# Attention with experts: GpSimd's splitting of the second and third chunk of expert weights in a group is placed at other steps

## The edit

Where a group has a second chunk, its halves are split in steps 25 and 27 in place of 17 and 19; where it has a third, its halves are split in steps 31 and 33 in place of 27 and 29. The first chunk, the loads of the chunks (`CHUNK_STEPS`) and the sendings (`SEND_STEPS`) stay where they are, and so does the amount of work.

```diff
-SPLIT_STEPS = [[13, 15], [17, 19], [27, 29]]
+SPLIT_STEPS = [[13, 15], [25, 27], [31, 33]]
 CHUNK_STEPS = [2, 3, 20]
 BUILD_STEP = 6
```

## The computation

```python
def attn(x, w_qkv, w_o):                       # x: (4, 2048, 256), already normalised
    q, k, v = split(heads(x @ w_qkv), 3)       # 16 heads of 16
    scores = einsum('...hqd,...hkd->...hqk', q, k) / np.sqrt(d_model)
    scores = where(causal, scores, -1e30)
    return merge(einsum('...hqk,...hkd->...qhd', softmax(scores), v)) @ w_o

def ffn(x, gate_w, gate_up_proj, down_proj):   # 8 experts, 256 -> 2 x 256 -> 256
    weight, index = top_k(softmax(x @ gate_w.T), 2)      # normalised to a sum of 1
    gate, up = split(x @ gate_up_proj[e], 2)
    return sum over the two experts e of weight * ((silu(gate) * up) @ down_proj[e])

x = x + attn(layernorm(x), ...) + ffn(layernorm(x), ...)
```

## Baseline

| | before |
|---|---|
| time, median of 3 runs | 1988.03 us (1987.31 to 1989.78) |
| the profiled execution's own time, its span | 1988.26 us, 1986.5 us |
| busy: TensorE, VectorE, ScalarE, GpSimd | 95%, 80%, 78%, 39% |
| TensorE's mean granted clock in the span | 0.974 |

### One profiled run, no edit

How to read it: one execution, slowest core, us unless ns; L and a number is a source line. 1 busy time by engine, 2 the same in 40 slices (tenths; PEclk the granted TensorE clock), 3 DMA queues, 4 the chain that set the end, 5 groups by cost and what they waited for, 6 DMA issues and landing times. The chain is left out here.

```text
span 1986.5 us, 54989 instructions
## 1 busy us (share of the span) xinstructions
PE 1881.1 (95%) x20992; PEld 935.0 (47%) x20992; DVE 1587.8 (80%) x1890; ACT 1540.1 (78%) x3280; POOL 779.4 (39%) x1138
## 2 busy tenths in 40 slices
PE   5997799999999999999999999799999979999997
PEld 3554233334334333333433333688888853333333
DVE  7775899999999999999999999444444339999984
ACT  4664288899899989999999899555555659999984
POOL 4443122131635445254362745233333444335340
PEclk9998599999999999999999999999999979999998
DMA  5886335220441404314143241656665434636242
GB/s 179 253 256 170 67 131 169 108 42 16 117 91 58 106 32 112 83 63 98 35 116 77 82 100 48 195 159 199 195 191 163 121 89 144 156 97 165 79 129 85
DMA packets 166297, 237.08 MB, mean 119 GB/s; under 512 B 22361, under 2 KB 120934, under 8 KB 166052
## 3 DMA queue, kind: packets, MB, share of 16 engines
q1 hardware_dynamic: 147508, 180.56, 35.1%
q0 software_dynamic: 12960, 33.71, 4.7%
q10 hardware_dynamic: 5584, 19.42, 2.5%
HBM read 131.09 MB, written 103.56 MB: 118 GB/s over the span
## 5 line engine op out<-in xcount | busy, mean ns | idle before, releaser
L1631 ACT ACTIVATE prob<-pS 128x512 f32<-128x512 f32 (+3 forms) x2560 | 1175.9, 537 | 133.5 <-PE pS L1700 111.8
L1430 DVE TENSOR_REDUCE part_max<-pM 128x2 f32<-128x1024 f32 (+1 forms) x1024 | 1151.0, 1186 | 74.0 <-PE pM L1672 52.0
L1717 PE MATMUL pO<-prob,v_op 128*32 128x128 f32 (+3 forms) x9344 | 678.0, 377 | 8.4 <-POOL prob L1374 6.7
L1700 PE MATMUL pS<-q_op,k_op 50*128 50x512 f16 (+3 forms) x2560 | 646.1, 354 | 3.1 <-ACT prob L1631 1.6
L1672 PE MATMUL pM<-k_op,q_op 48*128 48x512 f16 (+3 forms) x2560 | 555.5, 359 | 33.6 <-DVE part_max L1430 14.9
L1700 PEld LDWEIGHTS pS<-q_op,k_op 50*128 50x128 f16 x2560 | 185.0, 93 | 443.1 <-ACT prob L1631 376.2
L1374 POOL TENSOR_SCALAR_AFFINE_SELECT prob<-prob 128x512 f32<-128x512 f32 x256 | 162.6, 637 | 443.3 <-ACT prob L1631 442.2
L1717 PEld LDWEIGHTS pO<-prob,v_op 128*32 128x32 f32 x9344 | 197.9, 108 | 283.8 <-issue 202.1
L2041 PE MATMUL pGU<-xgT,v_low 128*128 128x256 f16 x1704 | 199.4, 274 | 2.4 <-ACT xgT L1947 2.4
L1672 PEld LDWEIGHTS pM<-k_op,q_op 48*128 48x128 f16 x2560 | 137.5, 94 | 109.9 <-DVE part_max L1430 56.5
L2041 PEld LDWEIGHTS pGU<-xgT,v_low 128*128 x1704 | 165.3, 98 | 32.1 <-issue 6.1
(11 more groups left out here) (178 smaller groups left out, 1435.6 us busy)
## 6 DMA issues: line engine op xcount, KB each, us to landing
slot_d<-clear ACTq DMA_DIRECT2D x36, 516.0 KB, 2.7
split_d<-parts SPq DMA_DIRECT2D x64, 256.0 KB, 2.6
rows<-xn_d SPq DMA_DIRECT2D x64, 256.0 KB
v_low<-y_d SPq DMA_DIRECT2D x32, 512.0 KB, 6.7
q_op<-split_d SPq DMA_DIRECT2D x96, 128.0 KB, 4.6
k_op<-split_d SPq DMA_DIRECT2D x96, 128.0 KB, 7.5
rows<-slot_d SPq DMA_DIRECT2D x36, 258.0 KB
xg<-slot_d SPq DMA_DIRECT2D x35, 258.0 KB, 2.9
```

The source lines that it names most:

```text
L1430: nc.vector.tensor_reduce(part_max[c % 2][:, :, pairs[0], qt % QT, slot], pM[bank][:, :, 0:w], AX.X, ALU.max).then_inc(bank_read[bank], 1)
L1631: nc.scalar.activation(prob[s % RING][:, h, w0:CH], pS[score_bank(GH * s + h)][:, w0:CH], ACT.Exp, scale=kappa).then_inc(exp_done, 1)
L1700: nc.tensor.matmul(pS[score_bank(GH * s + h)][:, w0:CH], k_op[u][rows, i, kt * P:(kt + 1) * P], q_op[u][rows, i, c * CH + w0:(c + 1) * CH] ...
L1717: last = nc.tensor.matmul(pO[h * VW:(h + 1) * VW, w0:w1], v_op[u][:, kt, h, :], prob[s % RING][:, h, w0:w1], start=kt == 0 and w0 == 0, st ...
```

## Forecast, written ahead of the run

In the attention TensorE, ScalarE and VectorE run in step; GpSimd matters only where a mask comes late. Five groups times 1.40 us give 7.0 us, 1988.0 to 1981.0 us, 8 times in 10 between 1979.0 and 1984.0.

## Timing with the edit

Run time stayed within half a per cent, down by 0.48%.

| | before | after |
|---|---|---|
| time, median of 6 runs | 1988.25 us (1987.31 to 1989.78) | 1979.40 us (1976.39 to 1983.06) |
| the profiled execution's own time, its span | 1988.26 us, 1986.5 us | 1981.32 us, 1979.6 us |
| busy us: TensorE, VectorE, ScalarE, GpSimd | 1881.1, 1587.8, 1540.1, 779.4 | 1881.5, 1588.3, 1540.6, 780.4 |
| TensorE's mean granted clock in the span | 0.974 | 0.972 |

The two medians are 8.85 us apart. The ratio after to before is 0.9952, with a 95% interval of 0.9943 to 0.9962: by it 9.5 us of 1988 are gone (7.6 to 11.3). Faster was right; 7.0 us was too little. No engine's busy time differs by more than 1 us, so it is waits that have gone.

The account below looks back on a forecast made before the run.

Parts of the forecast that it names:

- Faster: Whole kernel: faster by over 0.2%, chance 0.87; within 0.2% had 0.10, slower by over 0.2% had 0.03.
- steps 24 to 35 have room: GpSimd after the masks: no masks in these steps, so about 6 us of moved work fits, fold of step 29 on time.
- price for a late fold: Fold of step 29: 2.56 of 6 us covered, TensorE waits 3.5 us in five groups, 17.5 us, ending at 1998.5 us.
- 5 x 1.40 us: Mask of step 20 in groups 3, 5, 9, 10, 11: each 1.40 us late before, all recovered, 7.0 us.

## Afterwards

### Why the gain came, and why 7.0 us was too small

**The main cause is that a late causal mask no longer holds up TensorE.** GpSimd works through its list in a fixed order. In the kernel before, in groups with a second chunk of weights, it waited for no other engine from the mask of step 11 to that of step 20. These are 21.01 us in group 10 (its masks of steps 11 and 20, and between them the fold of step 18, without a wait), where group 8, with one chunk, needs 19.62 us including its waits:

```profile
1100.53 0.64 POOL L1374 TENSOR_SCALAR_AFFINE_SELECT prob<-prob 128x512 f32<-128x512 f32 x1
...
1116.58 0.25 POOL L1224 TENSOR_SCALAR shift_s<-shift 128x16 f32<-128x16 f32 x1
...
1121.54 0.64 POOL L1374 TENSOR_SCALAR_AFFINE_SELECT prob<-prob 128x512 f32<-128x512 f32 x1
```

The second chunk stood in that stretch and takes 6.00 us; GpSimd's waits there, seen when the chunk is gone, are 3.03 + 1.63 = 4.66 us. The difference, 1.34 us, is the lateness of the mask (1.40 us measured). With the chunk behind the masks, at steps 25 and 27, the five groups that have one fell from 83.91 to 85.14 us to 82.43 to 82.75 us. Moving only the second chunk gave the whole gain (ratio 0.9956); moving only the third gave none (0.9997). Putting the second chunk behind the fold of step 18 but still ahead of the mask made the mask 4.4 us late in group 10 and the kernel slower, 2003.2 us, with the fold on time: a late mask is enough for the loss.

**The place behind the masks is free.** The prediction held that steps 24 to 35 have room and that the fold of step 29 stays on time. It did: GpSimd still waited 0.19 to 0.20 us ahead of it in all five groups. The prediction's price for a late fold, 3.5 us in each of five groups, had two things wrong. It took the 2.56 us by which GpSimd was early in group 10, with a half of the third chunk ahead of the fold; in groups 3, 5 and 9 GpSimd was 6.3 us early. And a fold late by that much costs nothing: with the third chunk's first half left ahead of it as well, it ran 3.5 us later, was still done 1.2 us before TensorE needed it, and groups 10 and 11 took 82.43 us all the same.

**The step that failed is the size, 5 x 1.40 us.** The prediction measured the lateness of one mask in group 10 and took it for all five groups. By the traces the groups 3, 5, 9, 10 and 11 gained 1.40, 2.46, 1.61, 1.48 and 1.63 us, 8.58 in all; group 4 was 0.39 us longer, for a cause that was not followed up, and the attention's first part ended 8.23 us earlier. By the ratio the kernel gained 9.5 us (7.6 to 11.3). Two things were missing in the term.

First, a stretch without a wait passes on every other delay as well: the masks of step 20 came 1.62, 2.37, 1.52, 1.39 and 1.53 us earlier in the five groups, 8.43 us in place of 7.0. GpSimd's timeline before, group 5, steps 4 and 8:

```profile
675.44 0.19 POOL L1240 COPY rows<-tokens 128x2 int32<-128x2 int32 x1 [7.59 <-DMA rows<-xn_d]
...
679.97 0.64 POOL L1374 TENSOR_SCALAR_AFFINE_SELECT prob<-prob 128x512 f32<-128x512 f32 x1
```

A load of token rows landed late and put mask 8 at 24.58 us behind the previous group's mask 36, where a group with one chunk has 23.35. In the kernel before these 1.2 us stayed to the end: mask 20 at 50.77, 1.2 us more than in group 10. After the change the same load was as late (mask 8 at 24.52), and mask 20 stood at 48.40: the reserve of GpSimd took up all but 0.25 us of it. In group 9 before, mask 20 stood 0.28 us further behind than in group 10, and one cast of the second chunk's split had waited 0.46 us in place of 0.17.

Second, about 0.1 us more was lost between mask 20 and mask 36 in groups 5, 9, 10 and 11 (34.37 us in group 10 before, 34.28 after). Group 3 goes the other way there (34.37 and 34.59): with the second chunk moved, TensorE waited 0.47 us for its mask of step 23, where the other four groups have 0.15 to 0.16.

**A second consumer was overlooked.** The prediction saw only the mask. The chunk's first half stood ahead of the fold of step 18 too, and TensorE transposes that fold's result one step later. Before, TensorE waited for it as well, by its timeline at step 19 of group 5 and of group 10:

```profile
702.32 0.22 PE L1686 MATMUL pM<-ident_h,shift_p 128*32 128x128 f16 x1 [1.25 <-issue]
...
1117.71 0.22 PE L1686 MATMUL pM<-ident_h,shift_p 128*32 128x128 f16 x1 [0.35 <-issue]
```

In groups 3, 5, 9, 10 and 11 these waits were 0.57, 1.25, 0.62, 0.35 and 0.49 us, while the wait for the mask at step 23 was 1.13 us in each. So the groups differ at the fold, and group 10, from which the prediction took its number, has the smallest wait there. After the change the waits at the fold are gone. They did not come on top of the mask's lateness, but were a part of it sat out earlier: group 10's loss was 1.48 us, near the mask's 1.40 alone, and with the second chunk behind the fold, the mask 4.41 us late and the fold on time, it was 4.51 us. But the mask alone would not have given the gain: with the first half put back at step 17, and the mask on time, the late fold cost 0.59 us in each of the groups 10 and 11, and the kernel took 1984.8 us, a gain of 4.6 us by its ratio in place of 9.5. My expectation for that run counted 4.66 us as free where only 3.03 were.

**Contention does not show.** Splitting at other steps could slow other engines at those steps. It does not show here: the reduces that fill VectorE in the attention took 1186 ns on average before and 1185 after, and ScalarE's exponentials 537 and 538 ns. In groups 3 to 11 before, reduces of 128x1024 that ran for more than half of their time beside a split took 1220 ns on average, and those with no split beside them 1219. The Trainium skill, GPSIMD Engine Reference, "1. Specifications", says that GpSimd shares its SBUF interfaces with VectorE, with contention where VectorE's instruction is in a 2-port perf mode or has two inputs in SBUF. These reduces have one input, `pM`, in PSUM, and the trace shows no contention for them.

**What stays open:** the profiled execution after lost 1.3 us behind the attention's first part, and the six times after spread over 6.7 us (2.5 in the six before). Such a spread is not new: 19 runs of the kernel before, beside the experiments, spread over 8.3 us, from 1986.1 us at a mean granted clock of 0.976 to 1994.4 us at 0.971; after, 1976.4 us went with 0.975 and 1983.1 us with 0.973. The granted clock at the hand-over to the experts was 0.86 before and 0.80 after in the traces; whether that makes the 1.3 us was not tried.

### What to carry to other kernels

For an engine that does side work in a fixed order, find the stretches between two pieces of work that others wait for, and read its waits in them: their sum up to a deadline is what fits ahead of it, and work behind a wait can't use that wait. Check each deadline on its own, the near consumer too: here 3.03 us were free ahead of the fold, 1.63 between fold and mask. And a stretch with no wait left costs more than its own excess, since a late transfer ahead of it is passed on, here in full (1.2 us in group 5); so take the loss from each group's own period, not from one group times their number.

### What the runs showed of the hardware

In a split GpSimd's scaling of 128x512 float32 by one number per partition takes 1.58 us, the cast behind it 0.61 us and the subtraction of two tensors 1.16 us: the scaling, with one tensor to read, was the dearest of the three.
